# Half products through three PSUM banks in turn, with sums and loads placed elsewhere, in an attention and expert kernel

## What was changed

Half products may use a third bank: in chunks with jobs the one of pV0 and pV1 that the running job does not use, over a range of steps, and in the two product chunks without jobs the upper half of pA. The denominators of a chunk with products always take pB0 or pB1. The first sums move from steps 8 to 11 to steps 10 and 13, two at a time, ahead of DVE's activation sum. In product chunks with two jobs the rounded copy of the last activation sum goes from ScalarE to DVE. On the SyncE queue the key stores and half of the token loads (or all) are issued before the stores of the weight sums.

```diff
-def ring_table(): ...
-RG, RD, RUSER = ring_table()
+def third_bank(g, i):
+    if not in_products(g):
+        return None
+    if NJOB[g] == 0:
+        return 4 if i >= 4 else None
+    lo, hi = (6 if g in DEFER else 1), (28 if NJOB[g] == 1 else 16)
+    return 2 + (JB[g] + 1) % 2 if lo <= i < hi else None
+
+def bank_tables():
...
+    def take(key, allowed, user):
+        nonlocal tick
+        tick += 1
+        k = min(allowed, key=lambda x: turn[x])
+        bank[key], free[key], last[k], turn[k] = k, last[k], user, tick
+
     for g in range(NGC):
+        vis = visit_steps(g)
         for i in range(NST[g]):
+            tb = third_bank(g, i)
+            allowed = [0, 1] + ([tb] if tb is not None else [])
+            take((g, i), allowed, ("y", YB[g] + i + 1))
+            if NJOB[g] and i == den_step(g) and (NJOB[g] == 2 or in_products(g)):
+                take(("den", JB[g]), [0, 1], ("den", JB[g]))
+                denb[JB[g]] = bank["den", JB[g]]
...
-        B = [pB0[:, :], pB1[:, :]]
+        BK = [pB0[:, :], pB1[:, :], pV0[:, :], pV1[:, :], pA[:, 512:1024]]
...  SyncE
+                if gc in LNB:
+                    for j in range(2):
+                        x_load(LNB[gc] + j)
+                if p % 2 == 0 and c == 1:
+                    for i in range(16):
+                        kv_store(b, 0, i)
+                if gc in LNB:
+                    for j in range(2):
+                        if in_products(gc):
+                            block_loads(p, YB[gc] + 8 * j + 4)
+                            block_loads(p, YB[gc] + 8 * j + 8)
+                        if gc != 2:
+                            x_load(LNB[gc] + 2 + j)
                 if 0 < gc < NCHK:
...                  plain_store and sums_store
-                if p % 2 == 0 and c == 1:
-                    for i in range(16):
-                        kv_store(b, 0, i)
-                if gc in LNB:
-                    for j in range(4):
-                        x_load(LNB[gc] + j)
-                        if in_products(gc):
-                            block_loads(p, YB[gc] + 4 * j + 4)
+                if gc == 2:
+                    for j in range(2):
+                        x_load(LNB[gc] + 2 + j)
...  TensorE
+                    if i == 1 and gc > 0 and in_products(gc - 1) and NJOB[gc - 1] == 0:
+                        e.wait_ge(s_y, YB[gc])
...
+                        if n in VFREE:
+                            e.wait_ge(s_y, VFREE[n])
...
-                        ring_free(r)
+                        bank_free((gc, i))
...
-                            mm = e.matmul(B[r % 2], lhs, WB[NEED[gc, pos][0]][:, u, :],
+                            mm = e.matmul(pb, lhs, WB[NEED[gc, pos][0]][:, u, :],
...  ScalarE
-                if nj and in_products(gc):
-                    high_part(JB[gc + 1] - 1)
+                if nj == 1 and in_products(gc):
+                    high_part(JB[gc])
...  DVE
+                        if i in (10, 13):
+                            first_sum(gc, 0 if i == 10 else 2)
+                            first_sum(gc, 1 if i == 10 else 3)
                         if nj and steps.get(i - 3) is not None and steps[i - 3] < 4 * nj:
                             add_first(4 * JB[gc] + steps[i - 3])
-                        if 8 <= i < 12:
-                            first_sum(gc, i - 8)
...
+                if nj == 2 and prod:
+                    e.wait_ge(s_sum, 9 * JB[gc] + 16)
+                    e.wait_ge(s_ao, JB[gc] + 1)
+                    e.tensor_copy(out=hl[:, 0, :], in_=acc[:, :]).then_inc(s_sum, 1)
```

More of the change, by code:

```diff
@@ L110, in den_step @@
     return 22 if in_products(gc) else 10
-def ring_table():
-    rg, rd, user = {}, {}, []
+LNB = {1: 8, 2: 12, 17: 16, 18: 20, 33: 24, 34: 28}
+def third_bank(g, i):
[6 more added lines that the diff above has]
+def bank_tables():
+    bank, free, vfree, denb, last, turn = {}, {}, {}, {}, [None] * 5, [0] * 5
+    tick = 0
+    def take(key, allowed, user):
[3 more added lines that the diff above has]
+        bank[key], free[key], last[k], turn[k] = k, last[k], user, tick
     for g in range(NGC):
+        vis = visit_steps(g)
         for i in range(NST[g]):
[L117 to L122, removed]
-RG, RD, RUSER = ring_table()
-LNB = {1: 8, 2: 12, 17: 16, 18: 20, 33: 24, 34: 28}
+            tb = third_bank(g, i)
[4 more added lines that the diff above has]
+                denb[JB[g]] = bank["den", JB[g]]
+            v = vis.get(i)
+            if v in (2, 6) and v < 4 * NJOB[g]:
+                n = JB[g] + v // 4
+                k = 2 + n % 2
+                if last[k] is not None and last[k][0] == "y":
+                    vfree[n] = last[k][1]
+                last[k] = ("ao", n + 1)
+    return bank, free, vfree, denb
+BANK, FREE, VFREE, DENB = bank_tables()
 XT_NEED = [8, 16, 24, 32]
@@ L317, in den_bank @@
         def den_bank(n):
-            return B[RD[n] % 2] if n in RD else PV[(n + 1) % 2][:, :]
+            return BK[DENB[n]] if n in DENB else PV[(n + 1) % 2][:, :]
         @block.sync
@@ L738, in values @@
                             e.wait_ge(s_ao, n - 1)
-                        if n >= 1 and n - 1 not in RD:
+                        if n >= 1 and n - 1 not in DENB:
                             e.wait_ge(s_rb, 2 * n - 1)
+                        if n in VFREE:
+                            e.wait_ge(s_y, VFREE[n])
                         e.wait_ge(s_vl[n // 2 % 2], 16 * (n // 4 + 1))
@@ L748, in values, with bank_free @@
                                  XS[2 * (bt % 2) + d][:, 512:1024], start=st, stop=sp_).then_inc(s_av, 1)
-                def ring_free(r):
-                    if r >= 2:
-                        kind, v = RUSER[r - 2]
+                def bank_free(key):
+                    if FREE[key] is not None:
+                        kind, v = FREE[key]
                         if kind == "y":
                             e.wait_ge(s_y, v)
+                        elif kind == "ao":
+                            e.wait_ge(s_ao, v)
                         else:
@@ L758, in denominators @@
                 def denominators(n):
-                    if n in RD:
-                        ring_free(RD[n])
+                    if n in DENB:
+                        bank_free(("den", n))
                     elif n >= 1:
@@ L775, in _ @@
                 for i in range(NST[gc]):
-                    r = RG[gc, i]
+                    pb = BK[BANK[gc, i]]
                     if prod:
@@ L823, in _ @@
                             e.wait_ge(s_ow, 16 * (2 * p + 1))
-                        ring_free(r)
+                        bank_free((gc, i))
                         for u in range(8):
-                            mm = e.matmul(B[r % 2], h[:, u, t * 128:(t + 1) * 128], W2[:, dh, u, :],
+                            mm = e.matmul(pb, h[:, u, t * 128:(t + 1) * 128], W2[:, dh, u, :],
                                           start=(u == 0), stop=(u == 7))
@@ L1265, in _ @@
                     e.wait_ge(s_l2, YB[gc] + i + 1)
-                    pb = B[RG[gc, i] % 2]
+                    pb = BK[BANK[gc, i]]
                     if prod:
```

## The program it belongs to

```python
xn = _layernorm(x)                     # x: 16 x 2048 x 1024
# attention: q from every token, k and v from a convolution of stride 2 over the tokens
q = xn @ q_w.T + q_b
xd = conv(xn, conv_w, stride 2) + conv_b
k = xd @ k_w.T + k_b;  v = xd @ v_w.T + v_b
s = softmax(q k^T / 8) v @ out_w.T + out_b       # 16 heads of 64
# gate: 8 experts; norm_g = g / (g + 1e-6) of the largest gate
h = gelu(einsum('nd,edh->neh', xn, w1) + b1)     # every expert, hidden 2048
y = einsum('neh,ehd->ned', h, w2) + b2
g = silu((y * norm_g).sum(over experts))
out = x + s * g
```

## Where the time went without the edit

| | before |
|---|---|
| three runs, us | 4456.6, 4457.7, 5021.8 |
| profiled execution, time and span, us | 4452.6, 4451.0 |
| TensorE busy, share of the span | 4166.4 us, 94% |
| DVE busy | 2179.6 us, 49% |
| ScalarE busy | 1648.3 us, 37% |
| GpSimd busy | 837.7 us, 19% |
| granted TensorE clock, die 0 and die 1 | 0.993, 0.992 |
| chain that ended last | PE 73%, DVE 12%, issue 8%, DMA 4% |

### Profiler output for the unedited kernel

How to read it: one execution, slowest core, us unless ns; L and a number is a source line. 1 busy time by engine, 2 the same in 40 slices (tenths; PEclk the granted TensorE clock), 3 DMA queues, 4 the chain that set the end, 5 groups by cost and what they waited for, 6 DMA issues and landing times.

```text
span 4451.0 us, 63518 instructions; the slowest of 8 cores (4431.4 to 4451.0 us)
## 1 busy us (share of the span) xinstructions
PE 4166.4 (94%) x19732; PEld 1738.0 (39%) x20130; DVE 2179.6 (49%) x3167; ACT 1648.3 (37%) x2196; POOL 837.7 (19%) x920
## 2 busy tenths in 40 slices
PE   7899999999998999999999998999999999999998
PEld 3344344444433333333444433333334333333333
DVE  4244645443555445544643454545555545445546
ACT  2224444333333433343322244443333433343342
POOL 2001011001002322222110033322220122222220
PEclk9999999999999999999999999999999999999999
DMA  9666465566554444443585433444455444444443
GB/s 177 133 142 151 100 142 124 121 134 146 114 124 107 86 98 101 91 99 92 116 154 113 95 89 87 86 90 100 95 112 121 98 97 100 96 99 98 99 96 106
DMA packets 208766, 492.97 MB, mean 111 GB/s; under 512 B 39352, under 2 KB 43576, under 8 KB 206912
## 3 DMA queue, kind: packets, MB, share of 16 engines
q0 software_dynamic: 97664, 209.82, 30.7%
q1 hardware_dynamic: 109920, 278.97, 19.7%
q10 hardware_dynamic: 864, 0.09, 0.0%
HBM read 619.94 MB, written 78.64 MB: 157 GB/s over the span
## 4 chain that ended last, share of the span: by engine, by line
PE 73%; DVE 12%; issue 8%; DMA 4%; POOL 1%; ACT 1%; DVEq 1%; SPq 0%; ACTq 0%; POOLq 0%
PE pA L667 37%; PE pB L826 14%; PE pB L807 11%; DVE y L1281 4%; PE pA L711 2%; DVE Mx L1281 2%; DVE h L1168 2%; PE pV L745 2%; PE pS L727 1%; DMA ows<-ow 1%; DVE acc L1196 1%; DMA xt<-x 1%; PE pA L727 1%; PE pS L637 1%; DMA out<-og 1%
## 5 line engine op out<-in xcount | busy, mean ns | idle before, releaser
L667 PE MATMUL pA<-xn,W 128*128 128x512 bf16 x8018 | 1790.3, 380 | 28.5 <-ACT h L925 16.1
L925 ACT ACTIVATE h<-pA,b1s 128x512 bf16<-128x512 f32 x1024 | 702.5, 687 | 1362.7 <-PE pA L667 1359.3
L667 PEld LDWEIGHTS pA<-xn,W 128*128 128x128 bf16 x8192 | 781.9, 98 | 963.2 <-issue 38.2
L807 PE MATMUL pB<-W,h 128*128 128x512 bf16 x3044 | 753.2, 381 | 127.4 <-DVE y L1281 63.5
L826 PE MATMUL pB<-W,h 128*128 128x512 bf16 x3118 | 722.8, 381 | 35.1 <-DVE y L1302 25.5
L451 POOL DMA_DIRECT2D W<-w x512 | 272.4, 532 | 1993.0 <-PE pA L667 1926.9
L1281 DVE TENSOR_TENSOR y<-pB,y 128x512 f32<-128x512 f32 x624 | 422.4, 686 | 182.1 <-PE pB L807 160.9
L807 PEld LDWEIGHTS pB<-W,h 128*128 128x128 bf16 x3120 | 266.2, 97 | 592.0 <-issue 355.3
L1302 DVE TENSOR_TENSOR y<-pB,y 128x512 f32<-128x512 f32 x336 | 231.5, 689 | 512.4 <-PE pB L826 511.3
L826 PEld LDWEIGHTS pB<-W,h 128*128 128x128 bf16 x3200 | 303.7, 98 | 430.1 <-issue 88.5
L1281 DVE TENSOR_TENSOR Mx<-pB,Mx 128x512 f32<-128x512 f32 x432 | 296.9, 691 | 169.9 <-PE pB L807 150.5
(11 more groups left out here) (153 smaller groups left out, 3554.4 us busy)
## 6 DMA issues: line engine op xcount, KB each, us to landing
W<-wc SPq DMA_DIRECT2D x285, 512.0 KB, 3.5
W<-w POOLq DMA_DIRECT2D x512, 256.0 KB, 4.1
W<-w POOLq DMA_DIRECT2D x88, 512.0 KB, 8.0
wc<-Mx SPq DMA_DIRECT2D x70, 512.0 KB, 11.1
wc<-W SPq DMA_DIRECT2D x32, 512.0 KB, 4.6
xt<-x SPq DMA_DIRECT2D x64, 256.0 KB, 4.3
out<-og SPq DMA_DIRECT2D x64, 256.0 KB, 2.8
xt<-x SPq DMA_DIRECT2D x24, 512.0 KB, 4.8
```

Source lines behind the costliest of these rows:

```text
L667: mm = e.matmul(A[i % 2], W1[:, u, cc, :], xn[half][:, cc, ts * 512:(ts + 1) * 512], start=(cc == 0), stop=(cc == 7))
L807: mm = e.matmul(B[r % 2], lhs, WB[NEED[gc, pos][0]][:, u, :], start=(u == 0), stop=(u == 3))
L925: e.activation(out=h[:, u, ts * 512:(ts + 1) * 512], in_=A[i % 2], func=AF.Gelu, bias=b1[:, uh * 8 + u, e_i:e_i + 1]).then_inc(s_h, 1)
```

## Forecast, written ahead of the run

TensorE was taken to bound the product chunks, lacking free banks; 115 us of addition waits and the 10.7 us token wait, together 125 us, gave 4457.7 - 125 = 4333 us, 8 times in 10 between 4290 and 4390 us.

## On the chip

The edit saved 4.6% of the run time.

The kernel became faster: it took 4250.6 and 4254.3 us against 4456.6 to 4459.7 us before, a ratio of 0.9539 (95% interval 0.9511 to 0.9567), or 205 us less. The profiled execution has a span of 4249.0 us, at a granted clock of 0.995 to 0.996 on all cores.

The account below looks back on a forecast made before the run.

Parts of the forecast that it names:

- the sentence on why TensorE waits: Product chunks: DVE keeps up with half products on average, falling behind only where other work sits between additions of 0.686 us.
- The term for the additions: TensorE's half products: three quarters of 152.7 us of waits for additions into y and Mx go, 115 us.
- 80 us of DVE time back: First sums moved to steps 10 and 13, while GpSimd is idle: 156 at 0.41 us each return about 80 us.
- The order of the queue: SyncE queue: token loads ahead of weight sum stores should remove one wait of 10.7 us for normalised tokens.
- The way in which the kernel could have ended slower: Step 22 of 37 product chunks with jobs: TensorE waits about 2.13 us each, addition waits return elsewhere; 4537 us.
- the third bank covers the bursts that stay: Product chunks: a pair of first sums and one addition are 1.5 us, less than two half products.
- the forecast that the chunks with two jobs would keep waits: Chunks with two jobs, like chunks 17 and 18, were named as where waits stay; no separate size.

## Review

### Why the prediction had the direction right and the size wrong

The forecast was 4333 us with a range of 4290 to 4390; the kernel took 4252 us. It forecast 125 us less and 205 us came.

The main cause of the outcome is the third bank: with it alone taken away the kernel took 4396 us, so it carries 144 of the 205 us. (The parts don't add up: taken away one at a time, the third bank, the new place of the first sums and the order of the queue cost 144, 50 and 37 us, 231 us in all.) The step that failed is the sentence on why TensorE waits: "DVE keeps up on average and falls behind only where other work sits between the additions". DVE does keep up, but with two banks that isn't enough. In a stretch with nothing between the additions, pairs of half products (four matmuls into one bank) started 2.04 us apart in place of 1.73 us, because a bank comes back only after 2.04 us: 1.20 us from the first of its four matmuls to the addition, 0.69 us of addition, 0.15 us back to TensorE. Comparing the rates of the two engines (0.86 us a product, 0.69 us an addition) tells nothing of that; the time round the ring had to be compared with the number of banks times 0.86 us. With three banks that is 2.6 us, and in a like stretch a half product started every 0.86 us. With two banks and the first sums left out altogether, the 2.04 us stayed and a chunk with one job still took 2.7 us more than with three banks.

The term for the additions was 115 us, three quarters of 152.7 us of recorded waits; the second layers of the product chunks became 159 us shorter. The share was not far off: of 159.4 us of recorded waits for additions 104 us went, two thirds. The price was wrong. A wait is recorded only from the modelled end of the last matmul, so a break in the stream costs up to about 0.16 us more than its row says, and that part is booked as busy. With and without the third bank, the same 20130 matmuls were busy 4130.1 and 4191.6 us; the recorded waits differed by 81 us, and both together make 142.5 of the 147.2 us between the spans. The Trainium skill says why in "TensorE: Matmul & The Clock Gate", section "Step-by-step: what each phase is for": the draining of one matmul overlaps the filling of the next, and an isolated matmul can't hide it. The trace agrees: 0.38 us for one by the profile's modelled end, 0.216 us from one start to the next.

The first sums were priced right on DVE, but they had no term of their own on TensorE's path. The forecast was 80 us of DVE time back; the changed kernel shows 72 us (145.4 to 73.1), because 34 of the 156 still met a GpSimd addition, and with two banks, where none did, it is 87 us. With two banks, in chunks with one job, that shortened the kernel by 15 us only, since the bank's way, not DVE, set the pace. With three banks it counts: with the sums put back alone the kernel took 4302 us, 50 us more.

The order of the queue was put at 10 us, from one wait of 10.7 us for normalised tokens. That was a misreading: the wait is the start of the kernel, before TensorE's first matmul, and it stayed (12.0 us). The gain was 37 us elsewhere: with the old order alone put back the kernel took 4290 us. What was overlooked is that DVE and ScalarE work in order: behind a late token load DVE held back an addition (TensorE's wait of 11.0 us, which the profile puts down to DVE's y), and behind a late key store ScalarE held back a Gelu (8.2 us, put down to ScalarE's h). Waits of this kind made 31.5 us with the old order put back, and about 7 us more went by TensorE's lower clock behind them.

The rounded copy that went from ScalarE to DVE had no term. The first layers behind product chunks with two jobs became 1.3 us shorter each (32.4 to 31.1 us, or 30.7 to 29.4 us), 9 us in all seven. They stayed so with the third bank, the new place of the sums and the order of the queue taken away in turn, which leaves the copy, but it wasn't tried by itself.

The way in which the kernel could have ended slower was a denominator in the ring and a later activation sum holding TensorE at step 22 in every product chunk with a job. With one job it didn't occur: in a late chunk of this kind TensorE's waits for additions went from ten, 3.1 us together, to one of 0.5 us. In the seven product chunks with two jobs, whose denominators were in the ring already, TensorE does wait at step 22, for 2.8 to 3.1 us before the change and 3.0 to 3.3 us after it, and these seven waits are 22.5 of the 55.2 us that are left. One of them after the change (acc<-acc,og is DVE's activation sum):

```profile
2641.49 1.23 DVE L1238 TENSOR_TENSOR acc<-acc,og 128x1024 f32<-128x1024 f32 x1 [3.80 <-POOL acc L538]
2642.63 1.28 DVE L1323 TENSOR_TENSOR Mx<-pB,Mx 128x512 f32<-128x512 f32 x2
2643.46 1.86 PE L849 MATMUL pB<-W,h 128*128 128x512 bf16 x4 [3.28 <-DVE Mx L1323]
```

DVE stands idle for 3.80 us until GpSimd has done the sum that its own builds on, with two additions queued behind. In these chunks the third bank is used only up to step 15. So "the third bank covers the bursts that stay" failed here, while the forecast that the chunks with two jobs would keep waits came true.

### What to carry to other kernels

For a ring of buffers between two engines compare the whole way of one buffer (fill, hand over, empty, hand back) with the number of buffers times the fill, not the rates of the two engines; here two banks were enough for products of eight matmuls (3.5 us for two; in the changed kernel 14 waits for their additions, 5.9 us together, in 400 products) and one too few for products of four (1.73 us against 2.04). A recorded wait on a pipelined engine is a lower bound: many short waits cost up to one unhidden drain each on top (0.16 us here). And where an engine waits for another that works in order, look what that one waited for before naming a cause.

### What the runs showed of the hardware

A first sum on DVE, with both inputs bf16 in SBUF, took 0.41 us alone and up to 1.75 us where it began while GpSimd was adding in SBUF; all 74 of that kind in the kernel before ended 0.28 us behind GpSimd's addition. The f32 additions with one input in PSUM stayed at 0.67 to 0.69 us beside the same GpSimd additions (0.68 us in the kernel with the sums put back, wholly within one of 2.18 us). With two banks and the sums placed where GpSimd is idle all 156 lay between 409 and 420 ns. The Trainium skill, "SBUF — State Buffer", section "Who interferes with whom", says that a DVE instruction with two SBUF inputs contends with a GpSimd instruction that reads SBUF, and one with at most one SBUF input doesn't (outside the 2-port perf modes); the trace agrees.

The mean granted clock of a core lay between 0.991 and 0.997 in all the profiled executions. With two banks TensorE waited 326 times for additions, all but seven times for 1.3 us or less, and it was 0.993 to 0.996; with three banks and 66 waits it was 0.995 to 0.996: short breaks between half products cost their own time here and next to no clock. Longer ones did cost clock. In the changed kernel the granted clock was 0.50, TensorE's level of 1.2 GHz, right behind the wait of 3.28 us shown above (start:end us, length, PE busy and matmuls, granted clock, DMA share, GB/s):

```profile
2643.46:2646.50 3.04, 3.04 (x10) 0.50 0.00 0
```

It fell so at five of the seven waits at step 22. The two kernels with the lowest mean, 0.991 to 0.993, are the one before and the one with the old order of the queue, which alone have waits of 7.6 us and more behind the start.
